# Layer stage of a decoder kernel: inverse norms by Ln and Exp on ScalarE, scores placed behind weighted values, rotary tables on GpSimd, new phase orders

## The diff under test

In the layer stage the nine operations `n0` to `n8` become one clamp on VectorE (`n`), a Ln on ScalarE (`e`) and an Exp with the factor -0.5 on ScalarE (`h`); GpSimd's scaling by the norms (`n0`, `n1` of its own) waits for `h`. ScalarE's function tables are now loaded by explicit calls ahead of Ln and Exp on one side and Gelu on the other, whenever the table at hand is another one. The products of the rotary tables leave VectorE, where six ran in a row, and go to GpSimd as single operations, one per tile from tile 24 to 29 of a layer, for the next layer. On TensorE the phase `s` (scores) stands directly behind `y` (weighted values). All four orders of the stage are new, and with them the lags of many phases, among them those of the three Gelus (`2g0`, `2g1`, `2g2`). The arithmetic of the other phases, the buffers and the transfers stay.

```diff
--- before.py
+++ after.py
@@ -105,13 +105,13 @@
 
 
 C_ORDER = {
-    "pe": "1b06 1a06 2g26 2a26 1v06 1b16 2a18 2g16 1a16 1y8 1q14 1k04 1x3 1v15 2tr5 1s6 1p07 2g07 1k14 1o8 1p17 "
-          "2o8 2a07 1q03",
-    "act": "2sh5 1f07 1q05 1b07 1a07 1s18 1v07 1a17 1b17 1f17 2g27 1q15 2g17 1o09 1o19 1x4 1k05 2tr6 1v16 1p08 2g08 "
-           "1k15 1s07 1p18",
-    "dve": "1q04 1n05 1d10 1n15 1d20 1n25 1n35 1d30 1n45 1i07 1n55 1d41 2a18 2tr5 1u17 2a26 1n65 1n75 1i17 1n85 1r04 "
-           "1q14 1r14 1s06 1s16 2sh4 1k04 2ag4 2ep4 1k14 1o8 2o8 1l14 2a07 1l04 1u06",
-    "pool": "1q16 1n17 2sh6 1q06 1k06 1k16 1p08 1d1 1p18 1n06",
+    "pe": "1k04 1p07 1k14 1p17 2g07 2o8 1o8 1b15 1a15 2g15 1q13 1a05 2g25 1b05 2a15 1v05 1q03 1v16 1y7 1s5 2a07 "
+          "1x2 2tr4 2a26",
+    "act": "1v06 1e5 1v17 1o08 1h5 1o18 1x3 1s06 1k04 1p07 2tr5 1k14 1p17 1s16 2g07 1b15 1a15 1q13 2g15 1a05 "
+           "2g25 1f05 2sh3 1b05 1f15 1q03",
+    "dve": "2a09 1s17 2a28 1u07 1k05 1k15 2o9 1l15 1o9 1i07 2ep5 1d21 1l05 1u17 2sh4 1q14 1n5 1d31 1d10 2tr5 "
+           "1i17 2a16 1q04 1s06 1r04 2ag4 1r14 1d42",
+    "pool": "1q06 1k06 1k16 1p08 2sh6 1p18 1d3 1q15 1n16 1n06",
 }
 NORM = ("d1", "d2", "d3", "d", "d4")
 for _kind in "12":
@@ -121,14 +121,13 @@
         MARKS["C" + _kind][_e] = [ph for _, _, ph in sorted(_seq)]
 MARKS["C1f"] = MARKS["C1"]
 MARKS["C1"] = {e: [ph for ph in MARKS["C1"][e] if ph not in NORM] for e in ENG}
-LAST_GELU = [ph for ph in MARKS["C2"]["act"] if ph[0] == "g"][-1]
 MARKS["C2f"] = dict(MARKS["C2"], dve=MARKS["C2"]["dve"] + ["x"])
 
-SLOT = {"ab": 14.8, "c": 11.6, "de": 25.4}
+SLOT = {"ab": 14.8, "c": 11.25, "de": 25.4}
 BEGIN = {
     "ab": {"pe": -0.7, "act": -3.5, "dve": -10.8, "pool": -18.7},
-    "c": {"pe": 469.1, "act": 460.6, "dve": 471.2, "pool": 459.6},
-    "de": {"pe": 3302.5, "act": 3287.2, "dve": 3283.2, "pool": 3316.1},
+    "c": {"pe": 482.5, "act": 484.2, "dve": 473.3, "pool": 463.2},
+    "de": {"pe": 3239.8, "act": 3223.5, "dve": 3222.9, "pool": 3321.6},
 }
 
 EMPTIED = {
@@ -921,6 +920,15 @@
                     kw["scale"] = scale
                 return se.activation(o, i, f, **kw)
 
+            loaded = [None]
+
+            def table(name):
+
+                if loaded[0] != name:
+                    se.preload_act_table_set(name)
+                    loaded[0] = name
+
+            table("natural_log_exp_and_others")
             w.wait_ge("k_a", 16 * len(SETS["a"]))
 
             def act_ab(u, ph):
@@ -974,7 +982,7 @@
             def act_c1(u, ph):
                 h = ph[-1]
                 b = c_bufs(u, int(h) if h in "01" else 0)
-                K = bank[u.bank[{"o": "y", "f": "s"}.get(ph[0], ph[0]) + ph[1:]]]
+                K = None if ph in "eh" else bank[u.bank[{"o": "y", "f": "s"}.get(ph[0], ph[0]) + ph[1:]]]
                 two, three, four = before(u, 2), before(u, 3), before(u, 4)
                 if ph == "x":
                     w.wait_ge(*u.on("pe", "x"))
@@ -1006,7 +1014,16 @@
                     for s in after_two(u):
                         w.wait_ge(*s)
                     o = copy(b.qT if ph[0] == "a" else b.kT, K)
+                elif ph == "e":
+                    table("natural_log_exp_and_others")
+                    w.wait_ge(*u.on("dve", "n"))
+                    o = act(sm_[u.at["t"] % 4][:, 5, 0:32], sm_[u.at["t"] % 4][:, 2, 0:32], ACT.Ln)
+                elif ph == "h":
+                    table("natural_log_exp_and_others")
+                    w.wait_ge(*u.on("act", "e"))
+                    o = act(sm_[u.at["t"] % 4][:, 5, 0:32], sm_[u.at["t"] % 4][:, 5, 0:32], ACT.Exp, scale=-0.5)
                 elif ph[0] == "s":
+                    table("natural_log_exp_and_others")
                     w.wait_ge(*u.on("dve", ph))
                     if three:
                         w.wait_ge(*three.on("pe", "p" + h))
@@ -1047,17 +1064,16 @@
                 elif ph[0] == "g":
                     n = int(ph[1])
                     m = BLK[n][1]
+                    table("gelu_and_others")
                     w.wait_ge(*u.on("pe", ph))
                     w.wait_ge("ones", 1)
                     o = act(b.hT[0:m, 512 * n:512 * n + 512], K[0:m, :], ACT.Gelu, bias=T["b1"][0:m, 6 * l + 3 + n:6 * l + 4 + n])
-                    if u is last2 and ph == LAST_GELU:
-                        o.then_inc(u.name("act", ph, sems), 1)
-                        se.preload_act_table_set("natural_log_exp_and_others")
-                        return
                 o.then_inc(u.name("act", ph, sems), 1)
 
             def act_de(u, ph):
                 t, b, sm = u.at["t"], de_bufs(u), de_bufs(u).sm
+                if ph in ("e0", "e1", "g1", "g2", "ex", "em", "x3"):
+                    table("natural_log_exp_and_others")
                 K = bank[u.bank[ph]] if ph in u.bank else None
                 if ph in u.bank and ph[0] != "h":
                     w.wait_ge(*u.on("pe", ph))
@@ -1244,19 +1260,6 @@
                            bc(sm[:, 4, 0:16], 8), ALU.mult)
                 o.then_inc(u.name("dve", ph, sems), 1)
 
-            def rope_tables(l):
-                w.wait_ge("wq", 16 * (l + 1))
-                w.wait_ge("k_c", 16 * len(SETS["c"]))
-                if l >= 2:
-                    for m in ("q0", "q1", "k0", "k1"):
-                        w.wait_ge(*uC1[(l - 2, NT - 1)].on("dve", m))
-                qsv = WB[:, OQS:OQS + 128].rearrange("p (a d) -> p a d", a=2)
-                for a in range(2):
-                    tt(rc[:, l % 2, a, :], T["rotc"][:, 64 * a:64 * a + 64], qsv[:, a, :], ALU.mult).then_inc(sems["rope"], 1)
-                    for h in range(2):
-                        tt(rs[:, l % 2, a, 32 * h:32 * h + 32], T["rots"][:, 64 * a + 32 * h:64 * a + 32 * h + 32],
-                           qsv[:, a, 32 - 32 * h:64 - 32 * h], ALU.mult).then_inc(sems["rope"], 1)
-
             def newton(u, o, a, t, i):
 
 
@@ -1278,8 +1281,6 @@
             def dve_c1(u, ph):
                 l, t, h = u.at["l"], u.at["t"], ph[-1]
                 sm = sm_[t % 4]
-                if (l == 0 and t == 0 or t == NT - 2 and l + 1 < depth) and ph == u.marks["dve"][0]:
-                    rope_tables(l + (t > 0))
                 if ph in NORM:
                     p = t % 4
                     if ph == "d1":
@@ -1296,13 +1297,9 @@
                         w.wait_ge(*u.on("pool", "d"))
                         o = ts(y_sb[:, t, :], x_sb[:, t, :], mv0[:, p, 0:1], sm_[p][:, 0, 17:18], ALU.subtract, ALU.mult)
                 elif ph[0] == "n":
-                    i = int(ph[1:])
-                    if i == 0:
-                        for m in ("r0", "r1", "l0", "l1"):
-                            w.wait_ge(*u.on("dve", m))
-                        o = stt(sm[:, 2, 0:32], sm[:, 1, 0:32], 1e-24, sm[:, 1, 0:32], ALU.max, ALU.max)
-                    else:
-                        o = newton(u, sm[:, 5, 0:32], sm[:, 2, 0:32], sm[:, 6, 0:32], i - 1)
+                    for m in ("r0", "r1", "l0", "l1"):
+                        w.wait_ge(*u.on("dve", m))
+                    o = ts(sm[:, 2, 0:32], sm[:, 1, 0:32], 1e-24, None, ALU.max)
                 elif ph == "o":
                     w.wait_ge(*u.on("pe", "o"))
                     o = tt(y_sb[:, t, :], y_sb[:, t, :], bank[u.bank["o"]][:, 0:128], ALU.add)
@@ -1631,9 +1628,31 @@
                     o = tt(g64(b.P[n]), g64(b.P[n]), bc(sm[:, 3, 8 * n:8 * n + 8], 64), ALU.subtract)
                 o.then_inc(u.name("pool", ph, sems), 1)
 
+            def rope_table(l, i):
+
+                if i == 0:
+                    w.wait_ge("wq", 16 * (l + 1))
+                    w.wait_ge("k_c", 16 * len(SETS["c"]))
+                    if l >= 2:
+                        for m in ("q0", "q1", "k0", "k1"):
+                            w.wait_ge(*uC1[(l - 2, NT - 1)].on("dve", m))
+                qsv = WB[:, OQS:OQS + 128].rearrange("p (a d) -> p a d", a=2)
+                a, n = i // 3, i % 3
+                if n == 0:
+                    o = tt(rc[:, l % 2, a, :], T["rotc"][:, 64 * a:64 * a + 64], qsv[:, a, :], ALU.mult)
+                else:
+                    c = 32 * (n - 1)
+                    o = tt(rs[:, l % 2, a, c:c + 32], T["rots"][:, 64 * a + c:64 * a + c + 32], qsv[:, a, 32 - c:64 - c], ALU.mult)
+                o.then_inc(sems["rope"], 1)
+
             def pool_c1(u, ph):
-                t, h = u.at["t"], ph[-1]
+                l, t, h = u.at["l"], u.at["t"], ph[-1]
                 sm = sm_[t % 4]
+                if ph == u.marks["pool"][0]:
+                    for i in range(6 if l + t == 0 else 0):
+                        rope_table(0, i)
+                    if 0 <= t - NT + 8 < 6 and l + 1 < depth:
+                        rope_table(l + 1, t - NT + 8)
                 if ph == "d":
                     w.wait_ge(*u.on("dve", "d3"))
                     inv_root(sm[:, 0, 17:18], sm[:, 0, 16:17], 1).then_inc(u.name("pool", ph, sems), 1)
@@ -1644,7 +1663,7 @@
```

(2 more changed lines are left out.)

## The program it belongs to

```python
def attn_layer(x, Wqkv, qs, ksc, Wo):          # 16 heads of 64, window 32
    q, k, v = split(x @ Wqkv)                   # 128 -> 3 x 1024
    q = l2norm(q) * qs ; k = l2norm(k) * ksc    # t / max(norm(t), 1e-12)
    q = q * cos * scale + rotate_half(q) * sin * scale
    k = k * cos / scale + rotate_half(k) * sin / scale
    return local_attention(q, k, v) @ Wo        # softmax over a band of 32
def ffn_layer(x, ...):
    xn = layernorm(x) ; a, gate = split(xn @ W1 + b1)
    return a * gelu(gate) @ W2 + b2
for i in range(6):
    x = attn_layer(shift_tokens(x), ...) + x
    x = ffn_layer(shift_tokens(x), ...) + x
```

## Where the time went without the edit

| | |
|---|---|
| time, median of 3 runs | 4329.48 us (4317.6 to 4334.51) |
| profiled execution, its own time | 4337.59 us |
| its span | 4335.7 us, mean granted clock 0.97 |
| PE busy | 4129.3 us, 95% |
| DVE busy | 3657.2 us, 84% |
| ACT busy | 3374.8 us, 78% |
| POOL busy | 2644.3 us, 61% |
| chain that ended last | PE 74%, DVE 14%, ACT 8% |

### Profiler output for the unedited kernel

One profiled execution on the slowest core, in us unless ns is written; L12 is line 12 of the kernel. 1 busy time (PEld: TensorE's weight loads), 2 busy tenths in 40 slices (PEclk: granted clock), 3 DMA queues, 4 the chain that ended last, 5 costly groups with the idle time before them and its releaser, 6 DMA issues.

```text
span 4335.7 us, 150399 instructions
## 1 busy us (share of the span) xinstructions
PE 4129.3 (95%) x61520; PEld 3085.9 (71%) x61520; DVE 3657.2 (84%) x11101; ACT 3374.8 (78%) x9585; POOL 2644.3 (61%) x2210
## 2 busy tenths in 40 slices
PE   7999989999999999999999999999999789999999
PEld 5777756666666666666666666666666578888888
DVE  4665699999999999999999999999999567766766
ACT  3455478989999899989999899989999556566665
POOL 3444477777777777767777777777777333333331
PEclk9888899999999999999999999999999889999999
DMA  3000000000000000000000000000000100000000
GB/s 103 4 4 4 5 2 4 4 4 4 29 5 3 4 29 4 4 4 3 29 5 4 4 29 4 4 4 9 26 9 9 29 2 4 4 4 4 4 4 7
DMA packets 65257, 46.42 MB, mean 11 GB/s; under 512 B 29220, under 2 KB 63032, under 8 KB 63800
## 3 DMA queue, kind: packets, MB, share of 16 engines
q1 hardware_dynamic: 64568, 36.78, 3.0%
HBM read 28.48 MB, written 2.10 MB: 7 GB/s over the span
## 4 chain that ended last, share of the span: by engine, by line
PE 74%; DVE 14%; ACT 8%; issue 2%; POOL 1%; SPq 0%; DMA 0%; DVEq 0%; POOLq 0%; ACTq 0%
PE ps L570 61%; PE ps L574 14%; DVE BIG L1133 5%; ACT BIG L922 4%; ACT BIG L914 4%; DVE sm L1144 3%; DVE BIG L1141 1%; POOL BIG L1594 1%; DVE BIG L1138 1%; DVE sm L1141 1%; ACT ps L914 1%; DVE BIG L1137 1%; DVE BIG L1211 0%; DVE sm L1133 0%; DVE x_sb L1133 0%
## 5 line engine op out<-in xcount | busy, mean ns | idle before, releaser
L570 PE MATMUL ps<-WB,BIG 128*128 128x128 f32 (+2 forms) x8576 | 1959.9, 365 | 64.6 <-DVE BIG L1141 46.1
L914 ACT ACTIVATE BIG<-ps 128x512 f32<-128x512 f32 (+5 forms) x3168 | 1440.8, 513 | 517.5 <-PE ps L574 337.9
L1594 POOL TENSOR_TENSOR BIG<-BIG,sm 128x512 f32<-128x512 f32 (+1 forms) x864 | 1223.1, 1425 | 700.3 <-DVE sm L1345 517.5
L570 PEld LDWEIGHTS ps<-WB,BIG 128*128 128x128 f32 (+1 forms) x8576 | 1142.3, 192 | 349.2 <-issue 178.0
L1594 POOL TENSOR_TENSOR BIG<-BIG 128x512 f32<-128x512 f32 x768 | 966.3, 1279 | 92.4 <-DVE BIG L1133 92.3
L574 PEld LDWEIGHTS ps<-t_ident,BIG 128*128 128x128 f32 x6016 | 725.8, 146 | 355.9 <-issue 232.6
L574 PE MATMUL ps<-t_ident,BIG 128*128 128x128 f32 x6016 | 915.9, 283 | 53.6 <-DVE BIG L1133 24.1
L1144 DVE TENSOR_REDUCE sm<-BIG 128x8 f32<-128x512 f32 (+3 forms) x1472 | 880.8, 615 | 36.1 <-ACT BIG L922 33.4
L570 PEld LDWEIGHTS ps<-BIG 64*64 64x64 f32 (+2 forms) x37888 | 629.7, 131 | 347.4 <-issue 159.7
L570 PE MATMUL ps<-BIG 64*64 64x64 f32 (+4 forms) x37888 | 767.0, 226 | 70.4 <-ACT ps L914 20.3
L1597 POOL TENSOR_TENSOR sm<-sm,halfn 128x1 f32<-128x1 f32 (+2 forms) x336 | 290.5, 871 | 750.2 <-DVE sm L1137 418.2
(11 more groups left out here) (121 smaller groups left out, 3037.6 us busy)
## 6 DMA issues: line engine op xcount, KB each, us to landing
WB<-in_Wqkv SPq DMA_DIRECT2D x6, 1536.0 KB, 7.1
XS<-y_sb SPq DMA_DIRECT2D x96, 63.0 KB
y_sb<-in_ctx SPq DMA_DIRECT2D x16, 256.0 KB, 3.3
WB<-in_Wo SPq DMA_DIRECT2D x6, 512.0 KB, 8.6
x_sb<-in_x SPq DMA_DIRECT2D x8, 256.0 KB, 5.0
WB<-in_F_W SPq DMA_DIRECT2D x1, 2048.0 KB, 8.9
WB<-in_F_W SPq DMA_DIRECT2D x8, 256.0 KB, 4.9
out<-x_sb SPq DMA_DIRECT2D x8, 256.0 KB, 2.3
```

Source lines behind the costliest of these rows:

```text
L570: return te.matmul(o, l, r, start=start, stop=stop, skip_group_check=not check)
L914: return se.activation(o, i, ACT.Copy)
L1594: return pe_.tensor_tensor(o, a, b, op)
```

## A guess before measuring

TensorE was taken to bound the layer stage; 5.1 us of switches plus two thirds of 8.4 us idle gave some 10.5 us per 500, 58 us over 2810, less a little for ScalarE: 4275 us, range 4225 to 4345.

## On the chip

Change in run time: -1.7%.

| | before | after |
|---|---|---|
| time, median | 4330.26 us (4317.6 to 4334.51, 4 runs) | 4253.71 us (4240.55 to 4263.92, 4 runs) |
| ratio to before | 1 | 0.9829, 95% interval 0.9805 to 0.9853 |
| profiled execution: span, mean granted clock | 4335.7 us, 0.970 | 4262.1 us, 0.965 |
| PE busy, PE instructions | 4129.3 us, 61520 | 4071.3 us, 61520 |

The kernel became 1.7% faster, about 74 us by the ratio. Of the 73.6 us by which the two spans differ, 58.0 us are PE's busy time (4129.3 - 4071.3), with the very same number of matmuls, and 15.6 us its idle time.

What follows compares the result with a forecast made beforehand.

Steps and rivals of the forecast that it cites:

- a little of it taken off for ScalarE: Layer stage: an unsized reduction of the summed gain, because ScalarE would be nearly full at 487 of about 490 us.
- The sign: Whole kernel: faster by over 0.5% at chance 0.70, within 0.5% at 0.14, slower at 0.16.
- the mechanism on TensorE: Layer stage: scores directly behind weighted values remove one switch per tile, 34 x 0.15 = 5.1 us in 500.
- the rotary tables, called off the path: Layer stage: GpSimd takes six tiny table products per layer, off the path; no gain was given for them.
- its idle term: TensorE, layer stage: about two thirds of the 8.4 us idle per 500 us goes, an estimate.
- It was to drop to about 80%: VectorE, layer stage: from 95% busy to about 80%, by losing eight of nine Newton operations per tile.
- some 59 us and the integer step: VectorE, 500 us of layer stage: some 59 of 65.8 us in two Newton rows go, beside the integer step.
- the two small operations: ScalarE, layer stage: two added per tile at some 0.2 us each, 13.6 us in 500.
- That it would just fit: ScalarE, layer stage: 452 + 35 = 487 us of about 490, fitting only back to back, where its operations overlap.
- The rival by which ScalarE, busy for 95% at most, would stretch 500 us to 513: Layer stage: ScalarE becomes the bound with 487 us of work, kernel about 4400 us; chance of slower 0.16.

## Review

### Why the forecast of 4275 us held, and which of its steps were off

The forecast was 58 us saved, a little of it taken off for ScalarE; the kernel went from 4330.26 to 4253.71 us, ratio 0.9829 (0.9805 to 0.9853), about 74 us. The sign and the mechanism on TensorE held. Several sizes did not, and the rotary tables, called off the path, were on it. That the sum came near is in part luck: its idle term was more than twice what the layer stage gave, and busy time fell that it left out.

Where a run below is said to be slower or faster by some us, that is its ratio to the kernel before on the same chip, times 4330.26 us.

**The main cause that was isolated: fewer switches between kinds of products on TensorE.** TensorE bounded the layer stage before: there it was idle for 8.4 us of 500, and taking the Newton steps off VectorE with all orders kept gave only 17 us (ratio 0.9961), although VectorE fell from 474 to 425 of 500 us. In the changed kernel, one 128x128 transposition put between weighted values and scores cost 34 us (ratio 0.9908 instead of 0.9829; the ends of the two intervals leave 12 to 57 us), and the busy time of the 64x64 products rose from 415.7 us back to 448.0, where the kernel before had 448.2. That is nearly half of the 74 us. The Trainium skill's page "TensorEngine Tiling (Array Packing)", section "Key Properties", says that changing the tiling mode drains TensorE; the traces fit that, as the same 129 products took 2.19 us in one run and 2.44 us cut in two.

**Adjacency: right mechanism, two errors that cancelled in part.** The forecast had 0.15 us for each of 192 tiles, 29 us, from the transpositions behind the small products (0.59 against 0.44 us). That counted the way out of the small products alone. The timelines show 0.25 us per switch pair, and the lags join the two phases for only three tiles of four: 144 x 0.25 = 36 us, and 34 us measured.

**The rotary tables: not off the path.** The forecast gave their move to GpSimd no price. In the kernel before, VectorE computed six of them in a row at each change of layer, and at four of the five changes TensorE stood 3.2 us, waiting for the VectorE products that follow them (at 1457, 1929, 2401 and 2873 us), 12.9 us in all. One of the four:

```profile
1926.80 1.01 DVE L1133 TENSOR_TENSOR rc<-t_rotc,WB 128x64 f32<-128x64 f32 x1
1927.73 2.49 DVE L1133 TENSOR_TENSOR rs<-t_rots,WB 128x32 f32<-128x32 f32 x2
1930.14 0.21 DVE L1133 TENSOR_TENSOR rc<-t_rotc,WB 128x64 f32<-128x64 f32 x1
1930.28 0.28 DVE L1133 TENSOR_TENSOR rs<-t_rots,WB 128x32 f32<-128x32 f32 x2
1931.88 1.98 PE L570 MATMUL ps<-BIG 64*64 64x64 f32 x64 [3.21 <-DVE BIG L1133]
```

Without the Newton steps, and the tables still on VectorE, four such waits of 2.6 us remained. In the changed kernel, with the tables on GpSimd, no wait of TensorE between 1400 and 3200 us is as long as 2 us. No run moved the tables alone, so this part is read from the traces and not shown by an experiment.

**TensorE's idle time: sized too high.** Two thirds of 8.4 us per 500 were to go, some 30 us over the stage. It fell to 4.4 us per 500, and over the whole stage from 65.7 us (2810 us less 2744.3 busy) to 52.5 us (2760 less 2707.5), about 13 us; over the whole span it fell by 15.6 us. Of the 4.0 us that went in the 500, the one wait behind the rotary tables was 3.2.

**TensorE's busy time: left out of the forecast but for adjacency.** It fell by 58.0 us with the same 61520 matmuls. The 64x64 products went from 448.2 to 415.7 us, the 512-column projections from 1165.2 to 1123.9, and the largest group of transpositions from 911.8 to 883.8. The projections before and after:

```profile
L570 PE MATMUL ps<-WB,BIG 128*128 128x512 f32 x2304 | 1165.2, 606 | 16.4 <-ACT BIG L922 9.3 <-DVE BIG L1133 5.0 <-ACT BIG L914 1.1
```

```profile
L569 PE MATMUL ps<-WB,BIG 128*128 128x512 f32 x2304 | 1123.9, 597 | 3.4 <-DVE BIG L1149 3.4
```

These falls add up to more than 58.0 us, since the records of neighbouring groups overlap, so they can't be split by subtraction. Why the projections and transpositions are shorter in the new orders was not isolated. The Trainium skill's page "Perfetto Trace Analysis", section "Identifying the Most-Contended Engine", warns that the matmul busy share is not a good measure of how close TensorE is to roofline, and gives as its reason that pipelined instructions look smaller in the trace. This pair of traces bears out the warning from another side: the same matmuls were busy for 58.0 us less.

**VectorE: the direction was right.** It was to drop to about 80% and did drop to 84%. Its rows were taken at their full busy time, some 59 us and the integer step:

```profile
L1141 DVE SCALAR_TENSOR_TENSOR sm<-sm,magic 128x32 uint32<-128x32 uint32 x34 | 14.6, 428 | 1.2
```

With these eight operations gone and the orders kept, VectorE lost only 49.0 us of 500 (473.9 to 424.9). The records of neighbouring operations overlap (the rows of this stretch add up to some 530 us, where the engine is busy for 473.9), and so a row's busy time is more than the engine gets back; the clamp that is left also takes 368 ns, where the group that it stood in averaged 272. (The 102 operations counted as additions are products in the code; the count of 34 tiles stands.) The work was called off the path but for the idle time that it caused; removed alone it gave 17 us.

**ScalarE: the load was foreseen, its price wasn't in the sum.** 34 table loads per 500 us came as forecast, 43.6 us, and the two small operations took 272 ns each, not 200. ScalarE stands at 492.7 of 500 us. That it would just fit was too mild: with Identity in place of Gelu, and so without any table load in the stage, the kernel was 26 us faster (ratio 0.9768 instead of 0.9829), even though that Identity took 835 ns where Gelu took 687. The rival by which ScalarE, busy for 95% at most, would stretch 500 us to 513 fell, since it reaches 98.5%.

A switch of tables costs more than its load, but not much. The timeline of the changed kernel around two of them:

```profile
1713.82 0.68 ACT L921 ACTIVATE BIG<-ps 128x512 f32<-128x512 f32 x1
1714.29 0.69 ACT L913 ACTIVATE BIG<-ps 128x512 f32<-128x512 f32 x1
1714.77 1.85 ACT L921 ACTIVATE BIG<-ps,sm 128x64 f32<-128x64 f32 x8
1716.34 0.76 ACT L921 ACTIVATE BIG<-ps 128x512 f32<-128x512 f32 x1
1717.12 1.28 ACT L928 ACT_TABLE_LOAD   x1
1718.41 1.26 ACT L921 ACTIVATE BIG<-ps,t_b 128x512 f32<-128x512 f32 x2
1719.57 0.59 ACT L921 ACTIVATE BIG<-ps 128x512 f32<-128x512 f32 x1
1720.17 1.28 ACT L928 ACT_TABLE_LOAD   x1
1721.46 0.23 ACT L921 ACTIVATE sm<-sm 128x32 f32<-128x32 f32 x1
```

From the start of such a 128x512 instruction to the next one takes 0.47 to 0.48 us in a row (1713.82, 1714.29, 1714.77). Ahead of a load it takes 0.78 or 0.60 us, as the load starts only behind the end of the instruction, and the next instruction starts 1.29 us after the load: some 1.4 to 1.6 us for the switch. The Trainium skill's page "ScalarE: Activation LUTs", section "What ACT_TABLE_LOAD costs", states 1283 ns for the load, which the trace shows, and a drain of 1380 ns with it, about 2.66 us in all; here the trace shows the shorter sum, and it decides.

**What stays open.** Adjacency (34 us in the new orders), VectorE's relief (17 us in the old ones) and the waits behind the rotary tables (12.9 us, from the trace) make some 62 of 74 us if they add, less the 2.4 us by which those waits fell without the Newton steps; no run shows that they add. The rest, and what the new orders gave beyond what a full ScalarE took back, was not split. The parts don't stand alone: Ln and Exp in the old orders took 4568.47 us, as ScalarE waited 30 us of 500 for the clamp; adjacency in the old orders took 4742.56 us, as the scores waited for ScalarE's masks and the projections for VectorE; and the Newton steps in the new orders took 4477.28 us, as transpositions waited for scaled q and k. Each used a placing of my own, so these runs show that the orders and the operations depend on each other, and not the best that each could reach.

### What to carry to other kernels

Where TensorE is nearly always busy, look at its order for switches between small packed products and full ones, and measure a pair of them from start to start in the timeline: here joining two equal phases was worth 34 us, and taking load off an engine that stood off the path 17 us. Look also for single long waits that an average over a stretch hides: a burst of six tiny operations on VectorE held TensorE for 3.2 us at four changes of layer. Work moved onto another engine must be costed at the new rate, with the table loads that it brings: here ScalarE went from 90% to 98% busy, and with all table loads gone the kernel was 26 us faster. Here an order tuned by hand was fit for one set of operations only: judge a part of a change inside the new order by undoing it there, since in the old one the added parts cost 5 to 9% here, at the places tried.

### What the runs showed of the hardware beyond expectation

Cutting a run of 128 small products by a single transposition costs 0.25 us, more than twice what that transposition takes among others (0.11 us, from 0.44 us for four). The tiny rotary products took VectorE very different times in one kernel: about 0.2 us each at the first change of layer (943 us), but 1.0 us for the first and 1.3 us for each of the next two of six at four later ones. A mean over a stretch hides that, as in the row of the kernel before, 1500 to 2000 us. GpSimd took 242 ns for each narrow one in the changed kernel and 298 ns for each wide one, though its spans in the profile are rough:

```profile
L1133 DVE TENSOR_TENSOR rs<-t_rots,WB 128x32 f32<-128x32 f32 x4 | 2.8, 731 | 0.0
```

```profile
L1591 POOL TENSOR_TENSOR rs<-t_rots,WB 128x32 f32<-128x32 f32 x24 | 5.7, 242 | 0.0
```

Why VectorE's were slow there is not shown.
